# Feed-forward mixture for two examples at once, value biases as a 126th row, output bias on GpSimd

## What was changed

- The mixture is made in odd steps alone, for examples b - 1 and b: six products into one bank of 3 x 125 columns. The third column block holds expert 2 of the even example in partitions 0 to 63 and of the odd one in 64 to 127. ScalarE copies the bank once. The output product of the even example comes in the same step, that of the odd one in the next (OT = 15), each with weights whose other half is zero.
- The values' bias is a 126th row of the value tiles, loaded once by DMA. Its partner is a 126th row of the transposed probabilities, the sum of the exponentials times the same weight. The bf16 product with ones is left for the 32 gate columns, and now comes last.
- GpSimd adds the output's bias to the residual two steps after its statistics.
- The loop body holds 16 steps, not 8, and there is one step more at the end.

```diff
-    ZS, ZT, VS, TL, TA, CV, LG, SC, PT, MX, OT, OA = 1, 2, 6, 6, 8, 9, 10, 12, 13, 14, 14, FFN_SKEW
+    ZS, ZT, VS, TL, TA, CV, LG, SC, PT, MX, OT, OA = 1, 2, 6, 6, 8, 9, 10, 12, 13, 14, 15, FFN_SKEW
...
+    def value(k):
+        return vodd[:, k % 8 // 2, :] if k % 2 else veven[:, k % 16 // 2, :]
...
-            if there(b, BATCH):
+            if (j - MX) % 2 and there(b, BATCH):
...
+                if due(b - 1):
+                    pe.wait_ge(a["mixT"], pairs(i, j, MX))
+                even, odd = value(j - MX - 1), value(j - MX)
                 pe.wait_ge(a["probT"], b + 1)
                 pe.wait_ge(a["v"], b + 1)
-                x, y = vv[(j - MX) % 8], probT[(j - MX) % 2]
-                nc.tensor.matmul(B_MIX[0:HD, 0:S], x[:, 0:HD], y[:, 0, :], start=True, stop=True)
-                nc.tensor.matmul(B_MIX[HD:128, 0:S], x[:, HD:128], y[:, 1, :], start=True, stop=True)
-                nc.tensor.matmul(B_MIX[0:HD, S:2 * S], x[:, 128:DIM], y[:, 2, :], start=True, stop=True)\
+                for n, x, y in ((0, even, probT[0]), (1, odd, probT[1])):
+                    nc.tensor.matmul(B_MIX[0:HD, n * S:(n + 1) * S], x[:, 0:HD], y[:, 0, :], start=True, stop=True)
+                    nc.tensor.matmul(B_MIX[HD:128, n * S:(n + 1) * S], x[:, HD:128], y[:, 1, :], start=True, stop=True)
+                nc.tensor.matmul(B_MIX[0:HD, 2 * S:3 * S], even[:, 128:DIM], probT[0][:, 2, :], start=True, stop=True)
+                nc.tensor.matmul(B_MIX[HD:128, 2 * S:3 * S], odd[:, 128:DIM], probT[1][:, 2, :], start=True, stop=True)\
                     .then_inc(p["mix"], 1)
...
-                nc.tensor.matmul(B_V[0:S, 0:DIM + NH], onesb[:, 0:S], f_bparts[:, :], start=True, stop=False)
                 for k, (x, w, r) in enumerate(PASSES):
-                    last = nc.tensor.matmul(B_V[0:S, 0:DIM + NH], zpart(x, u, s)[:, 0:S], w[:, r, 2 * DIM:FW],
-                                            start=False, stop=(k == len(PASSES) - 1))
-                last.then_inc(p["v"], 1)
+                    nc.tensor.matmul(B_V[0:S, 0:DIM + NH], zpart(x, u, s)[:, 0:S], w[:, r, 2 * DIM:FW],
+                                     start=(k == 0), stop=(k == len(PASSES) - 1), skip_group_check=True)
+                nc.tensor.matmul(B_V[0:S, DIM:DIM + NH], onesb[:, 0:S], f_bparts[:, :], start=False, stop=True,
+                                 skip_group_check=True).then_inc(p["v"], 1)
...
-                for n, k in enumerate((128, HD + 1)):
-                    last = nc.tensor.matmul(B_OUT[0:S, 0:DIM], mixT[(j - OT) % 2][0:k, n, :], f_wp[0:k, n, :],
-                                            start=(n == 0), stop=(n == 1))
-                last.then_inc(p["out"], 1)
+                x = mixT[(j - OT) % 4 // 2]
+                nc.tensor.matmul(B_OUT[0:S, 0:DIM], x[:, odd, :], f_wp[:, 0, :], start=True, stop=False)
+                nc.tensor.matmul(B_OUT[0:S, 0:DIM], x[:, 2, :], f_wp[:, 1 + odd, :], start=False, stop=True).then_inc(p["out"], 1)
...
-                x = mixT[(j - MX) % 2]
-                nc.scalar.activation(x[:, 0, :], B_MIX[:, 0:S], ACT.Copy)
-                nc.scalar.activation(x[0:HD, 1, :], B_MIX[0:HD, S:2 * S], ACT.Copy).then_inc(a["mixT"], 1)
+            if (j - MX) % 2 and there(b, BATCH):
+                act.wait_ge(p["mix"], pairs(i, j, MX) + 1)
+                nc.scalar.activation(mixT[(j - MX) % 4 // 2][:, :, :], B_MIX[:, 0:3 * S].rearrange("p (n s) -> p n s", n=3),
+                                     ACT.Copy).then_inc(a["mixT"], 1)
...
-                                                accum_out=den[u][:, e:e + 1])
+                                                accum_out=prob[u][:, e, S:SP])
...
+            b = t - 2
+            if there(b, BATCH):
+                if not there(t, BATCH):
+                    pool.wait_ge(d["z"], b + 1)
+                nc.gpsimd.tensor_tensor(h_all[:, b, 0:DIM], h_all[:, b, 0:DIM], f_bp[:, :], ALU.add).then_inc(g["resid"], 1)
```

More of the change, by code:

```diff
@@ L27 @@
 NG = BATCH // G
-ATT_SKEW, FFN_SKEW = 12, 15
+ATT_SKEW, FFN_SKEW = 12, 16
 EARLY = 0
@@ L76, in audio_tower @@
         f_bqk = sb("f_bqk", [128, 3])
-        f_bparts = sb("f_bparts", [128, DIM + NH], bf16)
-        f_wp = sb("f_wp", [128, 2, DIM])
+        f_bparts = sb("f_bparts", [128, NH], bf16)
+        f_bp = sb("f_bp", [S, DIM])
+        f_wp = sb("f_wp", [128, 3, DIM])
         f_wg2 = sb("f_wg2", [S, NE, NH + 1])
@@ L110, in audio_tower @@
         f_w = tmp("f_w", [128, 2, FW])
-        f_bvg = tmp("f_bvg", [3, DIM + NH])
+        f_bg = tmp("f_bg", [3, NH])
         y_all = tmp("y_all", [S, BATCH, NY])
@@ L151, in audio_tower @@
             (f_w[64:128, 1, :], ins["f_w"][128:DIM, :]), (f_bqk[:, :], ins["f_bqk"]),
-            (f_bvg[:, :], ins["f_bvg"].broadcast_to([3, DIM + NH])),
+            (f_bg[:, :], ins["f_bvg"][:, DIM:DIM + NH].broadcast_to([3, NH])),
             (f_wp[:, 0, :], ins["f_wp"][0:128, :]), (f_wp[0:HD, 1, :], ins["f_wp"][128:DIM, :]),
-            (f_wp[HD:HD + 1, 1, :], ins["f_bp"]),
+            (f_wp[HD:128, 2, :], ins["f_wp"][128:DIM, :]), (f_bp[:, :], ins["f_bp"].broadcast_to([S, DIM])),
             (f_wg2[:, :, :].rearrange("p e n -> p (e n)"), ins["f_wg2"].broadcast_to([S, NE * (NH + 1)])),
@@ L198, in _ @@
                 att["sync"](sp)
-                pipeline(sp, mix["sync"](sp), BATCH, 8, FFN_SKEW)
+                pipeline(sp, mix["sync"](sp), BATCH, 16, FFN_SKEW)
                 sp.wait_ge(mix["stored"], 16 * BATCH)
@@ L217, in both @@
                     att0(b, b % 4, b // 4)
-                    mix0(t, t % 8, t // 8)
+                    mix0(t, t % 16, t // 16)
                     att1(b, b % 4, b // 4)
-                    mix1(t, t % 8, t // 8)
-                    mix2(t, t % 8, t // 8)
+                    mix1(t, t % 16, t // 16)
+                    mix2(t, t % 16, t // 16)
                 joined(pe, att_step, mix_step, both)
@@ L322, in joined @@
         att(t, t % 4, t // 4)
-    ramp = -(-FFN_SKEW // 8)
+    ramp = -(-FFN_SKEW // 16)
     if before is not None:
         before(start)
-    for t in range(8 * ramp):
+    for t in range(16 * ramp):
         both(start + t, t)
-    with eng.Fori(ramp, BATCH // 8) as i:
-        for j in range(8):
-            mix(i * 8 + j, j, i)
+    with eng.Fori(ramp, BATCH // 16) as i:
+        for j in range(16):
+            mix(i * 16 + j, j, i)
     for t in range(BATCH, BATCH + FFN_SKEW):
-        mix(t, t % 8, t // 8)
+        mix(t, t % 16, t // 16)
 def there(t, items):
@@ L384, in tokens @@
     xg, x_in, frames = v["xg"], v["x_in"], v["frames"]
-    f_w, f_wh, f_wl, f_bvg, f_bparts, less_b = (v[n] for n in ("f_w", "f_wh", "f_wl", "f_bvg", "f_bparts", "less_b"))
+    f_w, f_wh, f_wl, f_bg, f_bparts, less_b = (v[n] for n in ("f_w", "f_wh", "f_wl", "f_bg", "f_bparts", "less_b"))
     f_bqk, f_bqs, f_cb, f_cbs = (v[n] for n in ("f_bqk", "f_bqs", "f_cb", "f_cbs"))
@@ L405, in tokens @@
     yrest = sb("yrest", [S, G, NY])
-    bp0, bp1 = sb("bp0", [3, DIM + NH], bf16), sb("bp1", [3, DIM + NH], bf16)
-    brest, bless = sb("brest", [3, DIM + NH]), sb("bless", [3, DIM + NH])
+    bp0, bp1 = sb("bp0", [3, NH], bf16), sb("bp1", [3, NH], bf16)
+    brest, bless = sb("brest", [3, NH]), sb("bless", [3, NH])
     first_log = sb("first_log", [128, 1])
@@ L638, in mixing @@
                 if t in (15, 16):
-                    part, whole = ((bp0, f_bvg), (bp1, brest))[t - 15]
+                    part, whole = ((bp0, f_bg), (bp1, brest))[t - 15]
                     if t == 15:
@@ L1187, in ffn_tiles @@
     nmax = [sb(f"f_nmax{i}", [S, NE]) for i in range(2)]
-    den = [sb(f"f_den{i}", [S, NE]) for i in range(2)]
     rden = [sb(f"f_rden{i}", [S, NE]) for i in range(2)]
@@ L1205, in ffn_late_tiles @@
     gprod = sb("f_gprod", [S, G, NE, NH + 1])
-    vv = [sb(f"f_v{i}", [S, DIM]) for i in range(8)]
+    veven, vodd = sb("f_veven", [SP, 8, DIM]), sb("f_vodd", [SP, 4, DIM])
     k01 = [sb(f"f_k01{i}", [128, G, S]) for i in range(2)]
     qk2 = [sb(f"f_qk2{i}", [128, G, S]) for i in range(2)]
-    prob = [sb(f"f_prob{i}", [S, NE, S]) for i in range(2)]
-    probT = [sb(f"f_probT{i}", [S, NE, S]) for i in range(2)]
-    mixT = [sb(f"f_mixT{i}", [128, 2, S]) for i in range(2)]
+    prob = [sb(f"f_prob{i}", [S, NE, SP]) for i in range(2)]
+    probT = [sb(f"f_probT{i}", [SP, NE, S]) for i in range(2)]
+    mixT = [sb(f"f_mixT{i}", [128, 3, S]) for i in range(2)]
     top = [sb(f"f_top{i}", [S, G, NE]) for i in range(2)]
-    return dict(vv=vv, k01=k01, qk2=qk2, prob=prob, probT=probT, gprod=gprod, mixT=mixT, top=top)
+    return dict(veven=veven, vodd=vodd, k01=k01, qk2=qk2, prob=prob, probT=probT, gprod=gprod, mixT=mixT, top=top)
 def ffn(nc, tiles, sem, bank, out, v):
@@ L1221, in ffn @@
     ident, identb, causalb, neg_half = v["ident"], v["identb"], v["causalb"], v["neg_half"]
-    f_wh, f_wl, f_bqk, f_bqs, f_bparts, f_wp, f_wg2, f_cw, f_cbs = (
```

(70 more changed lines are left out.)

8 lines of the change are left out of this document (2 added, 6 removed).

## The computation

```python
for e in range(E):                       # E = 3, HD = 64
    qe = q[:, :, e]
    ke = k[:, :, e]
    ve = x @ Wv[e] + bv[e]
    ...
    att = jnp.einsum('btd,bsd->bts', qe, ke) * scale
    ...
    att = _masked_softmax(att, mask[None])
    ys.append(jnp.einsum('bts,bsd->btd', att, ve))
ys = jnp.stack(ys, axis=2)
w_e = jnp.sum(jax.nn.one_hot(top_i, E, dtype=x.dtype) * top_w[..., None], axis=-2)
combined = (ys * w_e[..., None]).reshape(Bx, Tx, Cx)
return combined @ Wp + bp                # h = h + this
```

## The kernel as it stood

| | |
|---|---|
| median of 3 runs | 640.94 us (640.8 to 644.36) |
| profiled execution | 641.4 us |
| span of its profile | 639.6 us |
| busy PE / DVE / ACT / POOL | 605.2 / 537.0 / 514.3 / 319.9 us |
| chain that ended last, share of PE | 73% |
| granted TensorE clock, mean | 0.973 |
| HBM read / written | 5.15 / 6.14 MB |

### Profiler output for the unedited kernel

How to read it: one execution, slowest core, us unless ns; L and a number is a source line. 1 busy time by engine, 2 the same in 40 slices (tenths; PEclk the granted TensorE clock), 3 DMA queues, 4 the chain that set the end, 5 groups by cost and what they waited for, 6 DMA issues and landing times.

```text
span 639.6 us, 18784 instructions
## 1 busy us (share of the span) xinstructions
PE 605.2 (95%) x5389; PEld 486.4 (76%) x5389; DVE 537.0 (84%) x1746; ACT 514.3 (80%) x1645; POOL 319.9 (50%) x553
## 2 busy tenths in 40 slices
PE   5998678999999999999999899999999999999997
PEld 2564335788888888888877688888888888988875
DVE  1689879999999999999987788888888888888663
ACT  2899737999999999999997577887777877887764
POOL 2336765987777777777785233333333233333120
PEclk9999857999999999999999999999999999999999
DMA  4420000000000000000000000000000000000001
GB/s 120 122 73 14 4 2 0 3 3 0 0 0 0 0 0 0 0 0 0 0 3 2 2 8 23 23 24 24 23 19 24 24 24 19 24 24 24 28 24 37
DMA packets 19903, 11.84 MB, mean 19 GB/s; under 512 B 10302, under 2 KB 19576, under 8 KB 19868
## 3 DMA queue, kind: packets, MB, share of 16 engines
q1 hardware_dynamic: 19310, 11.27, 6.5%
q10 hardware_dynamic: 558, 0.14, 0.1%
HBM read 5.15 MB, written 6.14 MB: 18 GB/s over the span
## 4 chain that ended last, share of the span: by engine, by line
PE 73%; DVE 8%; issue 2%; ACT 2%; DVEq 0%; POOL 0%; ACTq 0%; POOLq 0%
PE bank L1341 8%; PE bank L846 7%; PE bank L1293 7%; PE bank L958 6%; PE bank L1354 6%; PE bank L945 6%; PE bank L1317 5%; PE bank L1304 3%; PE bank L854 3%; PE bank L1327 3%; PE bank L1276 2%; PE bank L1315 2%; PE bank L884 2%; PE bank L861 2%; PE bank L1306 2%
## 5 line engine op out<-in xcount | busy, mean ns | idle before, releaser
L1162 POOL TENSOR_TENSOR kl<-kf,kh 125x768 f16<-125x768 f32 x64 | 105.1, 1642 | 9.4 <-POOL kh L1156 1.1
L1561 POOL TENSOR_TENSOR f_rstd<-f_vare,neg_half 125x1 f32<-125x1 f32 x64 | 35.9, 561 | 126.5 <-DVE f_vare L1480 126.3
L974 ACT ACTIVATE kf<-bank,ln 125x384 f32<-125x384 f32 x128 | 74.3, 582 | 10.5 <-PE bank L854 5.5
L979 ACT ACTIVATE qf<-bank,ln 128x375 f32<-128x375 f32 x128 | 73.5, 574 | 1.7 <-PE bank L861 0.3
L1156 POOL CAST kh<-kf 125x768 f16<-125x768 f32 x64 | 52.6, 822 | 41.2 <-ACT kf L974 41.0
L1405 ACT ACTIVATE f_prob<-bank,f_nmax 125x125 f32<-125x125 f32 x192 | 66.8, 357 | 1.8 <-DVE f_nmax L1476 1.3
L1032 DVE TENSOR_REDUCE mxk<-bank 125x6 f32<-125x384 f32 x128 | 65.3, 551 | 2.2 <-PE bank L846 0.8
L1032 DVE TENSOR_REDUCE mx_all<-bank 125x384 f32 (+1 forms) x128 | 67.0, 529 | 0.1
L1069 DVE TENSOR_REDUCE cbd<-bank 64x90 f32<-64x270 f32 x128 | 55.3, 432 | 0.9
L958 PE MATMUL bank<-w_vo,rnT 84*125 84x192 f32 x256 | 52.6, 328 | 1.8 <-ACT rnT L1020 1.8
L1354 PE MATMUL bank<-f_wp,f_mixT 128*125 128x192 f32 (+1 forms) x256 | 52.9, 328 | 0.5 <-ACT f_mixT L1395 0.5
(11 more groups left out here) (228 smaller groups left out, 2103.6 us busy)
## 6 DMA issues: line engine op xcount, KB each, us to landing
out<-h_all SPq DMA_DIRECT2D x64, 93.8 KB
xg<-in_x SPq DMA_DIRECT2D x16, 195.3 KB
f_w<-in_f_w SPq DMA_DIRECT2D x1, 304.0 KB
f_w<-in_f_w SPq DMA_DIRECT2D x2, 152.0 KB
wqk_a<-in_wq SPq DMA_DIRECT2D x1, 144.0 KB
wqk_a<-in_wk SPq DMA_DIRECT2D x1, 144.0 KB
wv_a<-in_wv SPq DMA_DIRECT2D x1, 144.0 KB
projb<-in_projb SPq DMA_DIRECT2D x1, 144.0 KB
```

The costliest lines, as they stand in the source:

```text
L974: nc.scalar.activation(kf[u % 2][:, half * HALF:(half + 1) * HALF], B_X[half][0:S, 0:HALF], ACT.Exp, bias=ln4[0:S, :]).then_inc(a["ek"], 1)
L979: nc.scalar.activation(qf[u % 4][:, 3 * half:3 * half + 3, 0:S], B_X[half][:, 0:3 * S].rearrange("p (n s) -> p n s", n=3), ACT.Exp, bias=l ...
L1162: nc.gpsimd.tensor_tensor(kl[(j - KQ) % 2][0:S, :], kf[(j - KQ) % 2][:, :], kh[(j - KQ) % 2][0:S, :], ALU.subtract).then_inc(g["kl"], 1)
```

## Measured

New time over old: 1.0077, so slower.

The kernel after takes 646.89 us (median of 10 runs, 645.45 to 650.01), the one before beside it 641.88 us (640.8 to 644.48). The ratio is 1.0077 (95% interval 1.0057 to 1.0098): slower by 0.8%, where 627 us were forecast. The profiled execution took 649.38 us.

A forecast was written before the change was run, and what follows sets the result against it. The prediction took TensorE, without idle time in the feed-forward stage, as the bound: 0.23 us x 64 = 15 us, less about 0.5 us for the extra step, likeliest 627 us, range 620 to 635.

The forecast's parts named there:

- That TensorE bounds the stage: Feed-forward stage, last 260 us: TensorE has no idle time, so time taken from it comes off for each of 64 examples.
- What the change frees on TensorE: TensorE's mixture and bias products, feed-forward stage: 0.23 us x 64 = 15 us, less about 0.5 us for the extra step.
- three pairs of products for two: TensorE's mixture: third experts' products of two examples run side by side, 0.21 us for two examples, 0.10 for one.
- fewer turns between forms: TensorE's mixture: entering its form costs about 0.15 us, now paid every second step, 0.07 us less for each example.
- a bias product of 32 columns: TensorE's bias product, 32 columns where it streamed 224: loses about 0.06 us; the turn to bf16 and back stays.
- The way to the other side that the prediction named: ScalarE's later copy and a VectorE slowed by GpSimd delay scores 0.8 us per pair of steps: 26 us back, 652 us.

The follow-up runs named there:

- the addition, ahead of the root: The kernel after with GpSimd's addition of the output's bias moved ahead of its reciprocal root, which z waits for; 636.94 us, ratio 0.9935.

## Looking back

### Why the prediction was wrong

**The main cause of the measured outcome is GpSimd's addition of the output's bias: it blocks VectorE's operations and makes VectorE wait longer for GpSimd.** With that one instruction left out, the kernel after took 627.2 us, against 646.9 us with it and 641.4 before. With it VectorE's convolution products went from 0.72 to 1.07 us and the convolution's scaling from 0.53 to 0.81; without it they are back at 0.72 and 0.53. The three-column product of the weights went from 0.15 to 0.28 us on average and back to 0.17. What it met was GpSimd's gate product, which is old; in the kernel before with the bias moved, where TensorE's step was 4.56 us, it stayed at 0.15. The wait for GpSimd's keep tile (the weights of the experts that a frame keeps, made once for four examples) went from 7.5 us in 200 to 19.8, and without the addition it was 9.5.

**That TensorE bounds the stage: right before the change, not after.** The prediction took the step's end from TensorE alone (a step is one example in each piece of the pipeline). Before, VectorE waited 20.9 us in 200 for TensorE, 0.4 us in each step of 4.23 (mean distance from step to step of z, the normalised residual that VectorE makes). The change made both bounds move: TensorE's need fell, VectorE's rose, and VectorE took over. In the kernel after the step is 4.33 us and TensorE waits for VectorE's probabilities.

**What the change frees on TensorE: right in the sum, not in its terms.** The forecast was 0.23 us a step from three pairs of products for two, fewer turns between forms, and a bias product of 32 columns. Without GpSimd's addition the step fell from 4.23 to 3.98 us, by 0.25, and the time by 14.2 us, where 14.5 were summed up. In the 16 steps shared with attention only 1.1 us came off in all (from z's first start to its 17th 65.0 and 63.9 us). From the last product of the scores to the first of the values the starts lie 0.88 us apart before, and 1.10 and 0.14 in turn without the addition, 0.63 on average (means over 400 to 590 us). So the pairs and the turns gave 0.25 us, where 0.17 were forecast. From there to the transposes of the probabilities it is 0.70 and 0.69 us: the shorter bias product, forecast at 0.06, gave 0.01. That these errors cancel is luck. The pairs and the turns were not tried apart. The Trainium skill, page "TensorEngine Tiling (Array Packing)", section "Key Properties", says that different tiles of the array work in parallel, and that a turn from one tiling mode to another drains the engine. The trace agrees with the first: the even and the odd example's third products start 0.01 us apart.

**The step that failed: "What it adds is elsewhere. GpSimd's addition of 192 columns lands on an engine that is busy a third of the time."** GpSimd's idle time was there, but the addition does not only need GpSimd. It took 0.67 us on average, and in three steps of four it ran into the convolution, which VectorE does behind z. In the fourth it stood ahead of GpSimd's work on the keep tile, for which VectorE then waited. The prediction put both at nothing. Four kernels show how much, each over the kernel without the addition and for one step. "VectorE longer" is the growth of its operations (mean of the convolution's products x 1/2, of its scaling x 1/4, of the three-column product and of z x 1), "keep tile" that of the mean wait, divided by 4, "step" that of the distance of z's starts, and "time" the time over 627.2 us divided by 64:

| GpSimd's extra instruction | VectorE longer, us | keep tile, us | step, us | time, us |
|---|---|---|---|---|
| the addition, ahead of the root | 0.21 | 0.12 | 0.17 | 0.15 |
| the addition, behind the gate's work | 0.25 | 0.23 | 0.23 | 0.20 |
| the addition, as in the change | 0.35 | 0.27 | 0.34 | 0.31 |
| a memset of 0.65 us | 0.46 | 0.29 | 0.47 | 0.43 |

The instruction keeps GpSimd for 0.60 to 0.67 us in each row; what differs is which of VectorE's operations it meets. The rival, that GpSimd is merely late with the keep tile, has the same order but not the size. From the second row to the fourth that wait grows by about 0.05 us a step, VectorE's operations by 0.21, and the step by 0.23 (times 640.3, 646.9 and 654.5 us). Between these places it is the blocking that sets the time. Over the kernel without the addition both take part: there VectorE waited 0.24 us a step for TensorE and 0.06 for ScalarE, and in the kernel after for neither. So 0.35 and 0.27 us came on and 0.30 were spare, which leaves 0.32, where the step grew by 0.34. This is an account from the trace; no run took the one away and left the other.

The Trainium skill, page "SBUF — State Buffer", section "Who interferes with whom", says that VectorE and GpSimd share a pair of ports, that a VectorE instruction with two inputs in SBUF is blocked by a GpSimd instruction that reads SBUF, and that one in a two-port mode is blocked by any. The traces agree in kind: two tiles beside the addition (1.07 us for 0.72), one tile beside a memset (z, 0.87 us for 0.37; in which mode z ran the trace does not show). By that page the one to start first holds the ports for its whole length. Where the addition began 0.12 us after z, z stayed at 0.37 us, and where it began 0.04 us before, z took 0.67: both as the page has it. Two records differ, and they decide here. The convolution's product started 0.17 us into an addition of 0.71 and lost 0.34 us, less than the 0.54 that were left. And z started 0.10 us before the memset and still lost 0.50 us.

**The way to the other side that the prediction named: half right.** It had a VectorE slowed by GpSimd, but as an aid to ScalarE's queue behind a longer mixture, and needed 0.8 us in each pair of steps. ScalarE's later copy did no harm: without the addition TensorE waited only 0.8 us in 200 for the probabilities. VectorE alone was enough.

**The size of it.** The rest of the change frees 14.2 us and the addition costs 19.7. In the kernel before, where VectorE had its 0.4 us a step to spare, the same addition (the bias added twice, nothing taken away) cost about 5 us: 648.4 against 643.0. Where TensorE's step was 4.56 us (the bias moved to GpSimd alone, which made TensorE's output products dearer), VectorE still waited 16.2 us in 200 for TensorE, and TensorE's 0.33 us a step are all of the loss of 21.5 us. The less TensorE left VectorE to spare, the dearer the addition.

### What to carry to other kernels

Work moved to GpSimd can be paid by VectorE when the two meet, so look at VectorE's spare time, at which of its operations will stand beside the new instruction, and at what GpSimd does behind it that VectorE waits for, not at GpSimd's idle share. If it must go there, release it where VectorE reads a bank or reduces a tile: here that alone made 636.9 us of 646.9. And when one engine is made faster, count first how long the next one waited for it; here it was 0.4 us a step, not much more than what was to be gained.

### What the runs showed that was not expected

- A blocked operation shows no wait in the trace, only a longer time of its own. A three-column product took 0.69 us beside a GpSimd product of 0.96. The minimum and the median of a group (0.15 us both) against its maximum (0.70) give it away.
- Blocking runs both ways: GpSimd's comparison of 8 columns took 0.51 us beside VectorE's 378-column product, for 0.20.
- A memset on GpSimd, which reads nothing, did more harm than an addition of the same length (654.5 us against 646.9). By the records it began 0.1 us after z, and z took 0.87 us for 0.37; the addition began 0.12 us after z and left it at 0.37.
- On TensorE a second output product of 64 rows was dearer than one of 65. Output products and the transposes behind them took 1.20 us for 0.87, and the kernel 662.9 us where 65 rows took 648.4 (both with GpSimd's addition). The Trainium skill, page "TensorEngine Tiling (Array Packing)", section "Available Configurations", lists 64 rows as a tiling of its own. That the turn to it and back is the cost was not tried apart.
